# A gated two-way scan block on one core: residual added in place with three gate tiles of x, split column copy, later store, other token order

### Which function is being tuned?

```python
h = (x - mu) * jax.lax.rsqrt(var + LN_EPS) * ln_g + ln_b
x_in, gate = jnp.split(h @ w_in + b_in, 2, axis=-1)
gate = jax.nn.sigmoid(gate)
u = jax.nn.silu(depthwise_conv3x3(x_in, conv_w) + conv_b)   # per channel
seq_row = u.reshape(B, L, Dm)
seq_col = u.transpose(0, 2, 1, 3).reshape(B, L, Dm)
# bid: mean of the scan forward and the scan backward (r_t = a * r_(t-1) + b * u_t, then * c, plus d * u)
y = 0.5 * (bid(seq_row) + transpose_back(bid(seq_col)))
return x + (y * gate) @ w_out + b_out
```

### What does the change do?

- Token order: a job's 384 tokens were laid as three tiles of 128 consecutive tokens; now partition p holds tokens 3p to 3p+2. A load or store of x or of the output moves 3 KB runs in place of three runs of 1 KB. The transposes write every third column, so that the channel-major tiles keep their order, and the output projection reads its weights at a stride of three elements.
- The residual is added into the `xg` tile itself and stored from there; `xo` is gone, and there are three `xg` tiles, each with a semaphore for its load and one for its store. The load of the next gate tile waits for the store of the job that had the tile before, not for the residual of the job before last.
- The copy of u to column order was three instructions of 32 image rows in steps 0 to 2; it is six instructions in steps 0 to 5, each of two chunks of 8 rows, from the middle outward. VectorE waits for them one at a time.
- The store of the convolution input of step s is issued in step s+1, behind the load of x, not at the end of step s.
- ScalarE's norm of the next gate tile stands at one place in every step, and the second half of its period is unrolled.

```diff
@@ -120,8 +120,8 @@
-    x_t = x.rearrange("b h w d -> (b h w) d").rearrange("(g i p) d -> g p i d", i=TILES, p=P)
-    out_t = out.rearrange("b h w d -> (b h w) d").rearrange("(g i p) d -> g p i d", i=TILES, p=P)
+    x_t = x.rearrange("b h w d -> (b h w) d").rearrange("(g p i) d -> g p i d", i=TILES, p=P)
+    out_t = out.rearrange("b h w d -> (b h w) d").rearrange("(g p i) d -> g p i d", i=TILES, p=P)
@@ -159,9 +159,8 @@
-        xg = [sb(f"xg{e}", [P, TILES, D]) for e in range(2)]
+        xg = [sb(f"xg{r}", [P, TILES, D]) for r in range(3)]
         xn_g = sb("xn_g", [P, TILES, D])
-        xo = sb("xo", [P, TILES, D])
         xt_g = sb("xt_g", [P, KH, JOB])
@@ -176,7 +175,7 @@
-        sel = xo[:, :, :].rearrange("p t d -> p (t d)").rearrange("p (i m) -> p i m", m=P)
+        sel = xg[2][:, :, :].rearrange("p t d -> p (t d)").rearrange("p (i m) -> p i m", m=P)
         cw = sb("cw", [P, 9, KH])
@@ -239,7 +238,7 @@
-        xg_loaded = [sem(f"xg_loaded{e}") for e in range(2)]
+        xg_loaded = [sem(f"xg_loaded{r}") for r in range(3)]
         sg_loaded = sem("sg_loaded")
@@ -249,7 +248,8 @@
         o_added = sem("o_added")
-        o_stored = sem("o_stored")
+        o_stored = [sem(f"o_stored{r}") for r in range(3)]
+        tail_stored = sem("tail_stored")
@@ -300,7 +300,7 @@
-            return (xn_g, xo)[t % 2]
+            return (xn_g, xg[2])[t % 2]
@@ -353,7 +353,7 @@
-            base(sp, xin_stored, o_stored, by=16)
+            base(sp, xin_stored, by=16)
@@ -361,10 +361,10 @@
-            def load_xg(g, e):
-
-                sp.dma_start(xg[e][:, :, :], x_t[bass.ds(g, 1)].rearrange("o p i d -> (o p) i d")
-                             ).then_inc(xg_loaded[e], 16)
+            def load_xg(g, r):
+
+                sp.dma_start(xg[r][:, :, :], x_t[bass.ds(g, 1)].rearrange("o p i d -> (o p) i d")
+                             ).then_inc(xg_loaded[r], 16)
@@ -461,6 +461,10 @@
                         load_x(g + ahead, e)
+                    if s == 0 and (not static or -2 <= n <= UNITS - 3):
+                        store_conv_input(sp, n - 1, 1 - par, PER_UNIT - 1)
+                    elif s > 0 and x:
+                        store_conv_input(sp, n, par, s - 1)
@@ -473,15 +477,13 @@
                         g = g_job(n, s) + 1
-                        wait_alone(sp, o_added, g)
-                        load_xg(g, 1 - e)
+                        if not static or n > 2 or s > 1:
+                            wait_alone(sp, o_stored[(s + 1) % 3], ((n - 2) * (PER_UNIT // 3) + (s + 1) // 3) * 16)
+                        load_xg(g, (s + 1) % 3)
                     if storing and s < PIECES - 1:
...
                         load_tab(1)
-                    if x:
-                        store_conv_input(sp, n, par, s)
-
                 if gate and static and n == 2:
@@ -507,7 +509,7 @@
                     wait_alone(sp, o_added, finished(TAIL + t))
-                    sp.dma_start(out_t[TAIL + t], tail_tile(t).rearrange("p (i d) -> p i d", d=D)).then_inc(o_stored, 16)
+                    sp.dma_start(out_t[TAIL + t], tail_tile(t).rearrange("p (i d) -> p i d", d=D)).then_inc(tail_stored, 16)
@@ -516,7 +518,9 @@
             sp.wait_ge(xin_stored, 16 * (JOBS + 1))
-            sp.wait_ge(o_stored, 16 * (JOBS + 1))
+            for r in range(3):
+                sp.wait_ge(o_stored[r], 16 * (TAIL // 3))
+            sp.wait_ge(tail_stored, 16 * (JOBS - TAIL))
@@ -526,7 +530,7 @@
                     for k in range(KH):
-                        ins = pe.transpose(ps_t[:, k, t * P:(t + 1) * P], src[:, t, k * P:(k + 1) * P], ident[:, :])
+                        ins = pe.transpose(ps_t[:, k, 0:JOB].rearrange("c (p i) -> c i p", i=TILES)[:, t, :], src[:, t, k * P:(k + 1) * P], ident[:, :])
                 ins.then_inc(done, 1)
@@ -565,7 +569,7 @@
                     for k in range(KH):
-                        ins = pe.matmul(o, parts[k][:, t * P:(t + 1) * P], w_out_sb[:, k, :],
+                        ins = pe.matmul(o, parts[k].rearrange("c (p i) -> c i p", i=TILES)[:, t, :], w_out_sb[:, k, :],
                                         start=False, stop=(k == KH - 1))
@@ -660,11 +664,12 @@
-            def norm_g(g, e, pair):
+            def norm_g(n, s):
+                g = g_job(n, s)
                 wait_alone(act, ln_copied, g + 1)
-                wait_alone(act, xg_loaded[e], pair * 16 + 16)
+                wait_alone(act, xg_loaded[s % 3], ((n - 2) * (PER_UNIT // 3) + s // 3) * 16 + 16)
                 wait_alone(act, g_turned, before(g))
-                norm(xn_g, xg[e], ln_gt, g_norm)
+                norm(xn_g, xg[s % 3], ln_gt, g_norm)
@@ -676,11 +681,11 @@
-            def store_out(g):
+            def store_out(g, r):
...
                 wait_alone(act, o_added, finished(g))
-                act.dma_start(out_t[bass.ds(g, 1)].rearrange("o p i d -> (o p) i d"), xo[:, :, :]
-                              ).then_inc(o_stored, 16)
+                act.dma_start(out_t[bass.ds(g, 1)].rearrange("o p i d -> (o p) i d"), xg[r][:, :, :]
+                              ).then_inc(o_stored[r], 16)
@@ -688,7 +693,7 @@
                 if gate and static and n == 2:
-                    norm_g(0, 0, 0)
+                    norm_g(2, 0)
@@ -711,15 +716,16 @@
                         silu(n, 1 - par, s - 1, 1)
-                    if scan and fixed and s < STEPS:
+                    if scan and s < HALF:
...
                                 act.wait_ge(s_ready, n)
-                        R = HH // STEPS
-                        act.activation(u_col[:, :, R * s:R * (s + 1)].rearrange("p w h -> p h w"),
-                                       slot[par][:, R * s:R * (s + 1), :], ACT.Copy).then_inc(ucol_ready, 1)
+                        pair = slice(HALF - 1 - s, HALF + 1 + s, 2 * s + 1)
+                        act.activation(u_col[:, :, :].rearrange("p w (c r) -> p c r w", r=CR)[:, pair, :, :],
+                                       slot[par][:, :, :].rearrange("p (c r) w -> p c r w", r=CR)[:, pair, :, :],
+                                       ACT.Copy).then_inc(ucol_ready, 1)
                     if gate:
@@ -732,10 +738,9 @@
                     if gate and not (static and n == 2 and fixed and s == 0):
-                        store_out(gg - 1)
-                    late = fixed and s == 0
-                    if scan and gate and not late:
-                        norm_g(gg + 1, 1 - e, pair_of(g_job, n, s, e) + e)
+                        store_out(gg - 1, (s - 1) % 3)
+                    if gate:
+                        norm_g(n, s + 1)
                     if x:
@@ -744,8 +749,6 @@
                         ins.then_inc(x_out, 1)
-                    if scan and gate and late:
-                        norm_g(gg + 1, 1 - e, pair_of(g_job, n, s, e) + e)
                     if 0 <= set_up_step(n, s) < 2 * PARTS:
@@ -756,7 +759,7 @@
                         wait_alone(act, s_stored[r], n * 16)
-                run_steps(act, 1, final_x or (static and n < -1), step)
+                run_steps(act, 1, True, step)
@@ -768,7 +771,7 @@
                     if t == 1:
-                        wait_alone(act, o_stored, TAIL * 16 + 16)
+                        wait_alone(act, o_stored[2], TAIL // 3 * 16)
                     norm(tail_norm(t), tail_tile(t).rearrange("p (i d) -> p i d", d=D), ln_gt, g_norm)
@@ -788,7 +791,7 @@
                 evict_tail(0)
-                store_out(TAIL - 1)
+                store_out(TAIL - 1, 2)
                 norm_tail(1)
@@ -1030,12 +1033,11 @@
-                def add_residual(g, e):
+                def add_residual(g, r):
...
                     dve.wait_ge(o_proj, finished(g))
-                    dve.wait_ge(o_stored, g * 16 + 16)
-                    dve.tensor_tensor(xo[:, :, :].rearrange("p t d -> p (t d)"), ps_of[:, 0:TILES * D],
-                                      xg[e][:, :, :].rearrange("p t d -> p (t d)"), ALU.add).then_inc(o_added, 1)
+                    tokens = xg[r][:, :, :].rearrange("p t d -> p (t d)")
+                    dve.tensor_tensor(tokens, ps_of[:, 0:TILES * D], tokens, ALU.add).then_inc(o_added, 1)
@@ -1056,13 +1058,14 @@
                         dve.wait_ge(d_added, (n + 1) * PER_UNIT)
-                        dve.wait_ge(ucol_ready, (n + 1) * STEPS)
                     if c == 0 and q == 2:
...
                         dve.wait_ge(rows_added, (n + 1) * PER_UNIT)
+                    if phase == 0 and c >= HALF:
+                        dve.wait_ge(ucol_ready, n * HALF + (c - HALF + 1))
                     forward(n, src, phase, c)
@@ -1102,7 +1105,7 @@
                     if gate and scan and not (static and n == 2 and s == 0):
-                        add_residual(gg - 1, 1 - e)
+                        add_residual(gg - 1, (s - 1) % 3)
                     if scan:
@@ -1124,7 +1127,7 @@
                 if static and n == UNITS - 1:
-                    add_residual(g_job(n, PER_UNIT - 1), 1)
```

(1 more changed line is left out.)

### Where does the old version spend its time?

The page is one execution under the profiler, slowest core; times in us unless marked ns, Lnnn a source line. Parts: engine busy times, 40 slices in busy tenths (PEclk is TensorE's granted clock), DMA queues, the critical chain, the costliest instruction groups (busy, mean ns, idle before and its releaser), DMA issues.

```text
span 3360.5 us, 55668 instructions
## 1 busy us (share of the span) xinstructions
PE 2842.3 (85%) x17480; PEld 1574.3 (47%) x17480; DVE 2860.5 (85%) x3224; ACT 1891.8 (56%) x3138; POOL 1297.8 (39%) x1157
## 2 busy tenths in 40 slices
PE   4688667799999999899989999899999988885589
PEld 2343233445545555454445554454554544443366
DVE  4515999899998989889888999899898999899923
ACT  4667353657566575657556575656657553534255
POOL 3313566454443736335353645535362610000000
PEclk8899888999999999999999999999999999898899
DMA  6778787888888797878878787878888797874441
GB/s 223 268 183 197 184 236 183 243 243 268 242 248 262 221 284 228 243 237 256 257 216 273 224 272 237 242 241 256 262 230 281 226 274 205 244 198 146 147 153 67
DMA packets 567749, 764.60 MB, mean 228 GB/s; under 512 B 42049, under 2 KB 503361, under 8 KB 567489
## 3 DMA queue, kind: packets, MB, share of 16 engines
q1 hardware_dynamic: 500288, 695.55, 71.8%
q10 hardware_dynamic: 67200, 66.07, 5.6%
HBM read 521.62 MB, written 239.86 MB: 227 GB/s over the span
## 4 chain that ended last, share of the span: by engine, by line
issue 38%; POOL 27%; DVE 13%; PE 9%; DMA 7%; ACT 3%; SPq 2%; ACTq 0%; POOLq 0%; DVEq 0%
POOL ln_x L823 8%; POOL lt L818 6%; POOL ln_x L825 5%; DMA xg<-in_x_dram 5%; DVE slot L1015 4%; POOL lt L819 4%; PE ps_o L568 3%; PE ps_x L535 2%; POOL ln_gt L833 2%; DVE u_col L976 2%; POOL ln_ring L828 1%; PE ps_g L535 1%; DMA out_dram<-xo 1%; DVE u_col L995 1%; DVE hs L995 1%
## 5 line engine op out<-in xcount | busy, mean ns | idle before, releaser
L556 PE MATMUL ps_c<-cb,wc 128*32 128x380 f32 (+1 forms) x9216 | 844.0, 503 | 15.4 <-DMA cb<-xin_scratch 15.1
L818 POOL TENSOR_SCALAR lt<-mv 128x3 f32<-128x3 f32 x192 | 278.2, 1449 | 1359.9 <-DVE mv L958 1305.5
L535 PE MATMUL ps_x<-xt_x,w_in_sb 128*128 128x384 f32 x1536 | 567.4, 514 | 56.9 <-ACT xt_x L707 56.9
L568 PE MATMUL ps_o<-w_out_sb,sg 128*128 128x256 f32 x2016 | 545.2, 404 | 0.0
L535 PE MATMUL ps_g<-xt_g,w_in_sb 128*128 128x384 f32 x1440 | 511.7, 498 | 17.5 <-ACT xt_g L700 16.1
L556 PEld LDWEIGHTS ps_c<-cb,wc 128*32 128x32 f32 x9216 | 269.7, 112 | 469.7 <-issue 449.8
L655 ACT ACTIVATE xn_g<-xg,ln_gt 128x256 f32<-128x256 f32 x507 | 267.7, 593 | 390.2 <-DMA xg<-in_x_dram 387.3
L535 PEld LDWEIGHTS ps_x<-xt_x,w_in_sb 128*128 128x128 f32 x1536 | 285.1, 195 | 328.3 <-issue 120.2
L568 PEld LDWEIGHTS ps_o<-w_out_sb,sg 128*128 128x128 f32 x2016 | 372.2, 206 | 86.8 <-issue 19.5
L655 ACT ACTIVATE xa<-xa,ln_x 128x256 f32<-128x256 f32 x540 | 285.0, 599 | 205.7 <-POOL ln_ring L828 205.6
L535 PEld LDWEIGHTS ps_g<-xt_g,w_in_sb 128*128 128x128 f32 x1440 | 259.9, 190 | 262.4 <-issue 94.6
(11 more groups left out here) (107 smaller groups left out, 4038.4 us busy)
## 6 DMA issues: line engine op xcount, KB each, us to landing
tab<-ratio_scratch SPq DMA_DIRECT2D x386, 384.0 KB, 5.6
cb<-xin_scratch SPq DMA_DIRECT2D x768, 192.0 KB, 4.5
xin_scratch<-xs SPq DMA_DIRECT2D x192, 384.0 KB, 3.4
xa<-in_x_dram SPq DMA_DIRECT2D x182, 384.0 KB, 5.6
xg<-in_x_dram SPq DMA_DIRECT2D x181, 384.0 KB, 6.6
scan_scratch<-slot SPq DMA_DIRECT2D x84, 768.0 KB, 8.1
sg<-scan_scratch SPq DMA_DIRECT2D x168, 384.0 KB, 5.0
out_dram<-xo ACTq DMA_DIRECT2D x168, 384.0 KB, 6.4
```

The costliest lines, as they stand in the source:

```text
L535: ins = pe.matmul(ps_t[:, j, 0:JOB], w_in_sb[:, k, first + j * P:first + (j + 1) * P], src[:, k, :], start=(k == 0), stop=(k == KH - 1))
L556: ins = pe.matmul(acc[b][WIDE * g:WIDE * (g + 1), :, lo:hi], wc[:, j, g, dw + 1, b, :], cb[e][:, g, :, lo + dw:hi + dw], start=(dw == 0), ...
L568: ins = pe.matmul(o, parts[k][:, t * P:(t + 1) * P], w_out_sb[:, k, :], start=False, stop=(k == KH - 1))
L818: pool.tensor_scalar(lt[:, 0, :], mv[:, :, 1], 1.0, LN_EPS, ALU.mult, ALU.add).then_inc(ln_step, 1)
```

### How fast was the old version?

| | |
|---|---|
| measured, median of 3 runs | 3358.69 us (3356.7 to 3365.62) |
| profiled execution, its own time | 3362.3 us |
| its span | 3360.5 us |
| mean granted TensorE clock | 0.956 of full speed |
| TensorE matmuls busy | 2842.3 us, 85% |
| VectorE busy | 2860.5 us, 85% |
| ScalarE busy | 1891.8 us, 56% |
| GpSimd busy | 1297.8 us, 39% |
| SyncE's DMA queue | 500,288 packets, 695.55 MB, 71.8% of 16 engines' span |
| ScalarE's DMA queue | 67,200 packets, 66.07 MB, 5.6% |

### Faster or slower?

New time over old: 0.9678, so faster.

| | before | after |
|---|---|---|
| measured, median | 3361.43 us (3356.7 to 3365.62) | 3252.55 us (3248.86 to 3258.47) |
| span of the profiled execution | 3360.5 us | 3249.8 us |
| VectorE busy, and the rest of the span | 2860.5, 500.0 us | 2851.2, 398.6 us |
| TensorE matmuls busy | 2842.3 us | 2824.1 us |
| SyncE's DMA queue: packets, share of 16 engines' span | 500,288, 71.8% | 395,840, 74.9% |

The ratio is 0.9678, 95% interval 0.9657 to 0.9699: the kernel became 3.2% faster, 109 us. VectorE's idle time fell by 500.0 - 398.6 = 101.4 us of the 110.7 us by which the span fell; its own work hardly changed, so nearly all of any gain had to show there.

The account below looks back on a forecast made before the run. The prediction took VectorE and TensorE as nearly level, both held by the gate path. From 3358.7 us it took 70 us, two thirds of VectorE's 106 us of waits, giving about 3289 us; predicted 3290 us, range 3215 to 3370.

Parts of the forecast that it names:

- this link: SyncE waits for ScalarE's eviction of the convolution input before issuing the next step's loads, scan sums included; VectorE's sums wait 75.2 us.
- VectorE's own work stays: VectorE's own instructions stay, so the gain is a part of its 106 us of gate path waits in 2,400.
- ScalarE's wait for the gate tile lay behind it: Behind VectorE's and TensorE's waits stands ScalarE, waiting 375.5 us for the gate tile of x, 3.1 us at each of 122.
- the residual: The gate tile's load goes out only after the residual of the job before last; the third tile lets it go earlier.
- 3 KB runs in place of 1 KB ones shorten what the engines wait for: 3 KB runs shorten loads and stores; no separate size given.
- the split copy of u moves no work away and only spreads blocks: On ScalarE, the split copy spreads three long blocks over six steps and moves no work away; no separate size.
- two thirds of VectorE's 106 us on the gate path: VectorE's waits, 75.2 us for the scan sums and 31.0 us for the tanh; two thirds counted as gain, 70 us.
- The deduction of a third: Only two thirds of VectorE's 106 us of waits were counted as gain, 70 us.
- The rival, strided writes that slow the transposes: 924 gate transposes each 0.14 us longer, 130 us, convolution input's as much again; about 3450 us; chance of slower 0.16.
- start and end give nothing: Nothing counted from start and end, where the new store order and six copies may give a little back.

### Why was the prediction right, and which of its steps were not?

The time was forecast at 3290 us, a gain of 70, and measured at 3252.55 us, a gain of 109: right in direction, and a third of the gain too small. The stated range, 3215 to 3370 us, also held the time of the kernel before, so lying inside it says little; what counts is the steps.

- The cause. The later store is the change's whole measurable effect. With the store alone moved, the kernel before took 3263.03 us, against 3361.81 us without that in the same rounds; with the store alone moved back, the changed kernel took 3360.53 us, against 3362.31 us for the kernel before. TensorE's clock is not the reason: its mean was 0.956 of full speed before, 0.963 after, and 0.959 to 0.965 in the ten runs with the store moved back, which gained nothing. The chain is: SyncE issues in program order and stood, as the last thing in a step, at the wait for ScalarE's eviction of the convolution input; behind it stood the loads of the next step, that of the scan sums among them. The median load of the sums went out 5.1 us after its buffer was free, and goes out 0.24 us after it now; VectorE's wait for it, 75.2 us over the run, is gone. The prediction named this link, but as one of several.
- That VectorE's own work stays, so that the gain must come out of its idle time, held: that time fell by 101.4 us of the span's 110.7, and VectorE is busy 383 of 400 us in the middle now, against 365. The prediction did not see what set the length of most steps before: the loop from SyncE's store over the load of the gate tile, ScalarE's norm and its eviction to the next store. The median distance of two stores was 15.6 us with the loop and is 14.1 us now.
- That ScalarE's wait for the gate tile lay behind it held, but what ended this wait was read wrongly. The prediction put it down to the residual (the load waited until VectorE had added the residual of the job before last) and gave a part to the third tile. With the load held until that residual as before, the changed kernel took 3255.73 us, no slower; with the third tile in place but the store moved back, it gained nothing. The load was late because it, too, stood behind the store: with the store alone moved, ScalarE's wait between 600 and 2600 us fell from 333.4 to 122.5 us. A wait "for the DMA" names the last link only; the link before it was SyncE's place in its program.
- That 3 KB runs in place of 1 KB ones shorten what the engines wait for was wrong. With 1 KB runs the changed kernel took 3247.8 us. Packets fell from 567,749 to 420,299, but the time that SyncE's queue took hardly moved: 71.8% of 3360.5 us is 2413 us, 74.9% of 3249.8 us is 2434 us. Loads of x do land earlier in the changed kernel (5.2 us against 6.6 for the gate tile), but with 1 KB runs the same load also takes 5.2 us, with the store alone moved (1 KB runs) 4.9 us, and with the store moved back (3 KB runs) 6.4 us: the shorter landing came with the new times of issue.
- That the split copy of u moves no work away and only spreads blocks held, and it gained nothing: with the old copy the changed kernel took 3251.89 us. It exchanges a wait for the tanh (27.2 us between 600 and 2600 us with the old copy, 5.4 with the new) for one on the last copy (29.3 us).
- The size. The term was two thirds of VectorE's 106 us on the gate path, 70 us. Over the whole trace the waits moved by: sums -75.2, tanh 34.6 to 6.1, load of the convolution's x 123.9 to 100.6, last copy +31.4; together -75.2 - 28.5 - 23.3 + 31.4 = -95.6 us of the 101.4. (Of the rows left out, two moved against each other: 24.9 to 1.4 us and 8.8 to 24.5 us.) The deduction of a third had no row behind it: the wait for the sums went whole; the wait for the tanh was only exchanged for the one on the last copy (with the store alone moved it stayed, at 36.2 us); and the wait of VectorE's statistics for their x tile, whose load stood behind the store as well, was not counted at all. So the 70 us count a wait that was only exchanged and leave out one that shrank; that they came as near as they did is in part luck.
- The rival, strided writes that slow the transposes, did not come: 273 ns against 281 with columns in order. The Trainium skill, page "SBUF — State Buffer", section "Door 1: The DMA port swizzle", says that any non-contiguous PSUM access significantly slows matmuls; the 972 gate transposes of this trace, 128 columns of fp32 each at a stride of three elements, do not show it, and the measurement decides here. The gated sums, which TensorE loads from SBUF at that stride as the weights of the output projection, do load slower, 259 ns against 201, but beside the matmuls: a matmul of that projection takes 408 ns against 396, and with the old token order the changed kernel took 3247.8 us, no difference that can be measured.
- That start and end give nothing held nearly: from the first to the last save of the scan states the stretch fell by 2741.7 - 2636.1 = 105.6 us of the 110.7.

### What carries over to other kernels?

A queue that issues in program order is a resource like an engine: before pricing a late transfer, look at what its issuer waited for just before, and put each wait as late in the program as its consumer allows, behind the loads that need not wait for it. Follow the wait on until it ends or comes back to where it began: a queue that waits for an engine, which waits for a load of the same queue, is a loop, and one more buffer does not open it. When several helpers are put in together, ask of each which row it would empty and what else could release that row; here one of five parts did all of the work that can be measured, and ScalarE's waits for the gate tile, which pointed to the third tile, were for the larger part a link of that loop. Moving an issue to another engine's queue frees the first from the wait but may cost elsewhere: with the store at its old time but issued by ScalarE the changed kernel took 3290.22 us, with the whole gain in the steady stretch and 41 us lost in the start.

### What did the runs show of the hardware?

Transposes of fp32 into PSUM at a stride of three elements ran at the speed of contiguous ones (273 and 275 ns), while weight loads from SBUF at that stride took 259 ns in place of 202. Runs of 3 KB in place of 1 KB for x and the output left out 26% of the packets, yet lowered the time that SyncE's queue took by only 1% (2434 us; with 1 KB runs 75.7% of 3245.3 us, 2457 us). On issuing from several engines, the Trainium skill, page "DMA: Bandwidth & Descriptors", section "Issuing engines are not separate DMA queues", says that this saves only the issue time on the sequencer. Here the store's issue takes about 0.6 us, and moving it to ScalarE's queue took 2740.4 - 2629.8 = 110.6 us off the steady stretch. It is the wait ahead of the store, and not its issue, that is worth this: with the store still issued by SyncE, one step later, the stretch fell by nearly as much, 105.6 us.
